# Moving the tile table behind the gather index and the first tile's preparation ahead, in a routed expert kernel with a state-space layer

### What does this kernel compute?

```python
x = u                                     # 16 x 512 tokens of 256 features
xn = layernorm(x)
# _L0_attn_ref: y = scan(xn @ B_w.T) @ C_w.T + D * xn      (state dimension 64)
# _L0_ffn_ref:
num = einsum('bsd,ed->bse', inputs, waff)
aff = num / (x_norm * w_norm[None, None, :] + 1e-09)
cap = floor(S * sigmoid(aff.mean() - affinity_threshold))      # then clipped to 4..S
tcr = one_hot(argmax(softmax(aff)), E)                         # the token's expert, E = 8
ecr = (ranks < cap)                                            # top cap tokens of each (batch, expert)
masks = moveaxis(tcr * ecr, -1, 0)
def body(acc, expert):                                         # summed over the 8 experts
    W1e, b1e, W2e, b2e, me = expert
    xi = inputs * me[..., None]
    h = gelu(xi @ W1e + b1e, approximate=False)
    return acc + (h @ W2e + b2e)
out = x + attn(xn) + ffn(xn)
```

### What does the change do?

Seven edits of order. The table of experts per tile (`tile_expert`) is made after the gather index, under a semaphore of its own. GpSimd clears the gather buffers earlier and gathers four tiles, not three, before it adds up the zero rows. Zero rows 4 and 5 run on TensorE earlier, their copies later. TensorE loads tile 0's weight address ahead of its rows, and turns tile 1's rows in the middle of `up` of tile 0. ScalarE takes up tiles 0 and 1 one search pass earlier each, and splits tile 1's rows in the middle of `hidden` of tile 0. VectorE takes `largest` and the low parts of units 10 and 11 at other places; the bounds and scales of units 12 to 15 move to TensorE's step 2 and behind `drained(1, 1)`; `kept` moves behind `h_parts(2, 0)`; `out_scales` is done in two halves.

```diff
 # GpSimd
-            for m in range(3):
+            for m in range(4):
                 gates = rows_in(m, m, gates)
             for e in range(E):
                 add_zero_row(e)
...
-            for m in range(3, 5):
-                gates = step(m, m % 4, gates)
+            gates = out_and_base(-2, 0, 2, 0, gates)
+            gates = step(4, 0, gates)
 # ScalarE
-                act.wait_ge(s["g_pe"], (6, 6, 7, 8)[i])
+                act.wait_ge(s["g_pe"], (7, 7, 7, 8)[i])
...
                 if n == 5:
+                    act.wait_ge(s["wsum_ok"], EARLY + 2)
+                    act.wait_ge(s["scales_ok"], 1)
+                    step(0, 0)
                     zero_rows(2)
                     zero_rows(3)
-                if n == 6:
-                    act.wait_ge(s["wsum_ok"], UNITS)
-                    act.wait_ge(s["scales_ok"], 1)
-                    step(0, 0)
-                if n == 8:
+                if n == 7:
                     step(1, 1)
...
             def step(j, p):
-                if isinstance(j, int) and j in (3, 4):
+                if isinstance(j, int) and j == 0:
+                    hidden(0, lambda: split_x(1, 1))
+                elif isinstance(j, int) and j in (3, 4):
 # TensorE
             zero_row(3)
+            zero_row(4)
             tokens_of(0)
-            zero_row(4)
+            zero_row(5)
             for g in range(1, 4):
                 tokens_of(g)
             zero_row(6)
-            zero_row(5)
             zero_row(7)
...
                 if first == 0:
+
                     pe.wait_ge(s["rows_ok"], 1)
                     pe.wait_ge(s["base_ok"], B)
-                    pe.wait_ge(s["g_out"], PAIRS // 2)
-                up(j, p)
-                if first == 0:
-                    late_bounds()
+                    pe.wait_ge(s["g_out"], 1)
+
+                    def second_rows():
+                        pe.wait_ge(s["g_out"], 2)
+                        rows_t(1, 1, 0)
+                    up(0, 0, first_weights, second_rows)
+                else:
+                    up(j, p, up_weights(j))
...
                 if first > 0:
                     down(j - 1, 1 - p)
+                if first == 2:
+                    late_bounds()
...
+            first_weights = up_weights(0)
             rows_t(0, 0, 0)
 # VectorE
             v.tensor_copy(idx_all, iv).then_inc(s["idx_ok"], 1)
-            for n in (14, 12, 13):
-                largest(n)
+
+            tc = tcmp.rearrange("p (j e) -> p j e", e=E)
...
+            v.tensor_copy(tile_expert[:, :], te_f).then_inc(s["tiles_ok"], 1)
...
             tile_scales()
+            largest(14)
             x_low(0, 0)
-            largest(15)
+            largest(12)
+            largest(13)
+
+            x_low(1, 1)
+
+            dve.wait_ge(s["wsum_ok"], EARLY + 3)
+            h_parts(0, 0)
             low_part(10, raw[2])
             low_part(11, raw[3])
-
-            x_low(1, 1)
-            h_parts(0, 0)
-            late_scales()
             x_low(2, 0)
+
+            dve.wait_ge(s["wlo_ok"], EARLY)
             h_parts(1, 1)
-            out_scales()
+            largest(15)
+            link(v.memset(inv_out[:, E // 2:E], 1.0))
+            out_scales(0, E // 2, EARLY)
             drained(0, 0)
             x_low(3, 1)
-            kept()
             h_parts(2, 0)
             drained(1, 1)
+            late_scales()
+            kept()
+
+            dve.wait_ge(s["f_yr"], 2)
+            out_scales(E // 2, E, EARLY + 1)
             kept_places()
             x_low(4, 0)
             h_parts(3, 1)
```

More of the change, by code:

```diff
@@ L226, in moe_ssm_kernel @@
             "low_ok", "dve_chain", "r_pool", "bmax_ok", "bmax_out", "bmax_in", "bmax_used", "scales_ok",
-            "xnorm_ok", "xroot_ok", "gelu_ok", "aff_ok", "affsum_ok", "rows_t", "aff_t", "rows_ok", "oh_ok", "counts_ok", "exp_ok",
+            "xnorm_ok", "xroot_ok", "gelu_ok", "aff_ok", "affsum_ok", "rows_t", "aff_t", "rows_ok", "oh_ok", "counts_ok", "exp_ok", "counts_used", "tiles_ok",
             "search", "key_hi_ok", "hi_found", "key_lo_ok", "lo_found", "places_ok", "plane_used", "idx_ok",
@@ L399, in _ @@
                 last.then_inc(s["dx_ok"], 1)
+            for i in range(8):
+                pool.wait_ge(xn_out[i], 16)
+            pool.wait_ge(s["y_ok"], B)
+            for p in range(2):
+                g.memset(xg[p], 0.0).then_inc(s["cleared"], 1)
             pool.wait_ge(s["low_ok"], 1)
@@ L415, in _ @@
             gx, gb, sc = [s["gx0"], s["gx1"]], [s["gb0"], s["gb1"]], [s["sc0"], s["sc1"]]
[L417 to L421, removed]
             pool.wait_ge(s["cleared"], 2)
@@ L629, in split_x, with hidden @@
                              scale=XS).then_inc(s["f_xhi"], 1)
-            def hidden(j):
+            def hidden(j, between=None):
                 e = act.value_load(tile_expert[0:1, bass.ds(j, 1)], min_val=0, max_val=E - 1)
@@ L640, in hidden @@
                     ins.then_inc(s["f_gelu"], 1)
+                    if qt == 1 and between:
+                        between()
             def step(j, p):
-                if isinstance(j, int) and j in (3, 4):
+                if isinstance(j, int) and j == 0:
+                    hidden(0, lambda: split_x(1, 1))
+                elif isinstance(j, int) and j in (3, 4):
                     hidden(j)
@@ L746, in zero_row @@
                 if e == 4:
-                    pe.wait_ge(s["places_ok"], 1)
+                    pe.wait_ge(s["counts_used"], 1)
                 for c in range(C):
@@ L801, in late_bounds @@
                 for n in range(EARLY, UNITS):
-                    last = bound(n, ps_bu1[:, (n - EARLY) * P:(n - EARLY + 1) * P])
+                    last = bound(n, ps_num[:, (n - EARLY) * P:(n - EARLY + 1) * P])
                 last.then_inc(s["bound_ok"], 1)
@@ L822, in rows_t, with up_weights, up @@
                 last.then_inc(s["f_xt"], 1)
-            def up(j, p):
+            def up_weights(j):
                 e = pe.value_load(tile_expert[0:1, bass.ds(j, 1)], min_val=0, max_val=E - 1)
-                w0 = pe.snap(e * (2 * UW))
+                return pe.snap(e * (2 * UW))
+            def up(j, p, w0, between=None):
                 pe.wait_ge(s["f_xlo"], j + 1)
@@ L847, in down @@
                     pe.wait_ge(s["wlo_ok"], E + j + 1)
-                if isinstance(j, int) and j == 1:
-                    pe.wait_ge(s["wscale_ok"], EARLY + 1)
+                if isinstance(j, int) and j < 2:
+                    pe.wait_ge(s["g_out"], 3 + j)
                 for h in range(2):
@@ L864, in _ @@
             pe.wait_ge(s["idx_ok"], 1)
+            pe.wait_ge(s["tiles_ok"], 1)
             pe.wait_ge(s["wlo_ok"], E)
@@ L868, in step @@
                 first = j if isinstance(j, int) else PEEL
-                if first == 0:
-                    pe.wait_ge(s["g_out"], 2)
-                if first not in (3, 4):
+                if first not in (0, 3, 4):
                     rows_t(j + 1, 1 - p, k + p)
@@ L898, in _ @@
                     step(i * 2 + p, p, i)
-            up(NT - 1, 0)
+            up(NT - 1, 0, up_weights(NT - 1))
             down(NT - 2, 1)
@@ L975, in late_scales @@
                 dve.wait_ge(s["bound_ok"], EARLY + 1)
-                scale_from(EARLY, LATE, ps_bu1[:, 0:LATE * P])
+                scale_from(EARLY, LATE, ps_num[:, 0:LATE * P])
             def low_part(n, src):
@@ L1147, in _ @@
             link(v.tensor_tensor(n_e, ps_bu0[:, 0:E], w9[:, 0:E], ALU.subtract))
-            link(v.scalar_tensor_tensor(out=adj, in0=adj, scalar=float(W), in1=n_e, op0=ALU.mult, op1=ALU.add))
+            v.scalar_tensor_tensor(out=adj, in0=adj, scalar=float(W), in1=n_e, op0=ALU.mult, op1=ALU.add).then_inc(s["counts_used"], 1)
+            dve.wait_ge(s["counts_used"], 1)
             link(v.tensor_tensor(pos4.rearrange("p (e t) -> p e t", e=E), scan_e.rearrange("p (e t) -> p e t", e=E),
@@ L1190, in _ @@
                 places(g)
[L1192 to L1198, removed]
             group_out, found_in = ps_num[:, 0:4 * NS], part(work, TE, 4 * NS)
@@ L1212, in _ @@
             v.tensor_copy(idx_all, iv).then_inc(s["idx_ok"], 1)
-            for n in (14, 12, 13):
-                largest(n)
+            tc = tcmp.rearrange("p (j e) -> p j e", e=E)
+            link(v.tensor_tensor(tc, iota_f[:, 0:NT].rearrange("p (j a) -> p j a", a=1).to_broadcast([P, NT, E]),
+                                 t_incl.rearrange("p (a e) -> p a e", a=1).to_broadcast([P, NT, E]), ALU.is_ge))
+            te_f = part(work, 2 * TE + NS, NT)
+            link(v.tensor_reduce(te_f, tc, AX.X, ALU.add))
+            link(v.tensor_scalar(te_f, te_f, float(E - 1), None, ALU.min))
+            v.tensor_copy(tile_expert[:, :], te_f).then_inc(s["tiles_ok"], 1)
             def kept():
@@ L1264, in tile_scales, with out_scales @@
                 power_of_two(h_scale[:, :], small[:, 48:56], E, exp_h[:, :])
[L1266 to L1269, removed]
```

(10 more changed lines are left out.)

### What does the profiler show before the change?

One profiled execution on the slowest core, in us unless ns is written; L12 is line 12 of the kernel. 1 busy time (PEld: TensorE's weight loads), 2 busy tenths in 40 slices (PEclk: granted clock), 3 DMA queues, 4 the chain that ended last, 5 costly groups with the idle time before them and its releaser, 6 DMA issues.

```text
span 646.5 us, 15995 instructions
## 1 busy us (share of the span) xinstructions
PE 588.1 (91%) x4597; PEld 497.1 (77%) x4598; DVE 502.5 (78%) x971; ACT 339.4 (52%) x637; POOL 460.3 (71%) x629
## 2 busy tenths in 40 slices
PE   2988878997788989988999999999999999999994
PEld 1655556665677878877898989898898989898983
DVE  5789989997999598869778676767676777767673
ACT  4876859834957935633535353535343444444440
POOL 1999987950068726888878888887777787878463
PEclk9988868869888999999999999999999999999998
DMA  8995766718310205341222122222112112210100
GB/s 308 411 374 151 250 249 192 261 69 261 130 34 18 68 15 182 117 132 56 78 66 81 56 65 81 72 68 77 52 47 71 58 44 73 73 45 28 50 30 2
DMA packets 33587, 72.63 MB, mean 112 GB/s; under 512 B 6519, under 2 KB 19088, under 8 KB 33552
## 3 DMA queue, kind: packets, MB, share of 16 engines
q1 hardware_dynamic: 21488, 46.67, 20.5%
q0 software_dynamic: 11232, 25.20, 12.8%
q10 hardware_dynamic: 832, 0.31, 0.3%
HBM read 50.64 MB, written 27.00 MB: 120 GB/s over the span
## 4 chain that ended last, share of the span: by engine, by line
PE 63%; DVE 14%; issue 8%; ACT 7%; POOL 4%; DMA 2%; DVEq 0%; ACTq 0%; POOLq 0%; SPq 0%
PE ps_bu L860 8%; PE ps_bu L861 8%; PE ps_bu L862 8%; PE ps_t L836 4%; PE ps_t L837 4%; PE ps_t L838 4%; PE ps_y L838 4%; PE ps_y L837 4%; PE ps_y L836 4%; ACT area L525 2%; POOL out L452 2%; PE ps_y L707 2%; PE ps_bu L750 2%; PE ps_bu L693 2%; PE ps_t L750 1%
## 5 line engine op out<-in xcount | busy, mean ns | idle before, releaser
L860 PE MATMUL ps_bu<-area,ring 128*128 x624 | 170.1, 273 | 1.8 <-issue 1.7
L861 PE MATMUL ps_bu<-area,ring 128*128 x624 | 170.1, 273 | 0.0
L862 PE MATMUL ps_bu<-area,ring 128*128 x624 | 170.1, 273 | 0.0
L1295 DVE SCALAR_TENSOR_TENSOR ring<-ring,h_scale 128x512 f16<-128x512 f32 x156 | 118.3, 758 | 5.5
L638 ACT ACTIVATE ring<-ps_t,b1t,inv_in 128x256 f32<-128x256 f32 x156 | 79.4, 561 | 55.8 <-PE ps_t L838 50.8
L452 POOL DMA_INDIRECT out<-ring,idx_b x78 | 95.5, 1224 | 18.3 <-issue 13.5
L462 POOL DMA_INDIRECT work<-base_rows,idx_b x78 | 90.8, 1164 | 17.9 <-issue 15.2
L437 POOL DMA_INDIRECT work<-xn_rows,idx_x x78 | 84.2, 1079 | 26.5 <-issue 21.5
L1304 DVE SCALAR_TENSOR_TENSOR ring<-ps_bu,inv_out,work 128x256 f32<-128x256 f32 x78 | 34.1, 479 | 75.8 <-PE ps_bu L862 73.9
L638 ACT ACTIVATE ring<-ps_y,b1t,inv_in 128x256 f32<-128x256 f32 x156 | 79.4, 562 | 21.4 <-PE ps_y L838 20.8
L836 PE MATMUL ps_t<-work,area 128*128 128x256 f16 x312 | 86.2, 276 | 3.7 <-issue 3.1
(11 more groups left out here) (272 smaller groups left out, 1076.3 us busy)
## 6 DMA issues: line engine op xcount, KB each, us to landing
ring<-L_ffn_W SPq DMA_DIRECT2D x14, 1024.0 KB, 6.4
xn_rows<-area SPq DMA_DIRECT2D x8, 1024.0 KB, 8.9
base_rows<-area SPq DMA_DIRECT2D x8, 1024.0 KB, 6.8
area<-L_attn_u SPq DMA_DIRECT2D x7, 1024.0 KB, 18.1
work<-L_ffn_W SPq DMA_DIRECT2D x4, 1024.0 KB, 5.5
area<-L_ffn_W SPq DMA_DIRECT2D x2, 1024.0 KB, 5.6
work<-xn_rows,idx_x POOLq DMA_INDIRECT x78, 2.8
work<-base_rows,idx_b POOLq DMA_INDIRECT x78
```

The lines of the kernel that those rows point to most:

```text
L860: t.matmul(dst, hh, wh, start=(c == 0), stop=False)
L861: t.matmul(dst, hh, wl, start=False, stop=False)
L862: last = t.matmul(dst, hl, wh, start=False, stop=(c == C - 1))
L1295: v.scalar_tensor_tensor(out=hlo[p][:, cs], in0=h32[:, cs], scalar=h_scale[:, bass.ds(e, 1)], in1=hhi[p][:, cs], op0=ALU.mult, op1=ALU.sub ...
```

### How fast was the old version?

| | before |
|---|---|
| median of 3 runs | 648.55 us |
| the profiled execution's own time | 648.28 us |
| its span in the profile | 646.5 us |
| TensorE busy | 588.1 us (91%) |
| VectorE busy | 502.5 us (78%) |
| ScalarE busy | 339.4 us (52%) |
| GpSimd busy | 460.3 us (71%) |
| mean granted TensorE clock | 0.948 of full |

### What did the forecast say?

VectorE's unshortened chain through `kept` and `kept_places` to TensorE's `kept_slots` was taken as the bound. 648.55, minus 0.6 for earlier `kept_slots`, plus 1 for later x_low of tile 4, gave 649.0 us; range 644.5 to 653.

### What happened to the run time?

Change in run time: +0.47%.

| | before | after |
|---|---|---|
| median | 648.97 us (13 runs, 646.95 to 650.79) | 652.00 us (13 runs, 648.19 to 654.91) |
| the profiled execution's own time | 648.28 us | 651.56 us |
| its span in the profile | 646.5 us | 649.7 us |
| TensorE busy | 588.1 us | 588.5 us |
| VectorE busy | 502.5 us | 501.2 us |

The ratio is 1.0047, 95% interval 1.0028 to 1.0067: the change costs 3.0 us, 0.47%. The busy times of TensorE and VectorE differ by 0.4 and 1.3 us; what differs is mainly waiting.

The account below looks back on a forecast made before the run.

Parts of the forecast that it names:

- the head start: At tile 0's `up` on TensorE: starts near 190.4 us, 6.5 us earlier; TensorE, ahead by 5 us, waits about 6 at `kept_rows`.
- the likeliest of the three bands: Whole kernel's time within 0.5% of before, chance 0.5; faster or slower by over 0.5% had 0.25 each.
- The start of the first tile: Tile 0's first `up` on TensorE: from 196.88 us to near 190.4, 6.5 us earlier.
- The gather index: With the 3.4 us tile table moved behind it, the index ends near 181.5 us instead of 184.06.
- Why the head start gives no shorter time: VectorE from index to `kept_slots`: about 49 us of work, not shortened; about 1 us small operations and 5 us idles added.
- 648.55 - 0.6 + 1: Whole kernel: time before, less `kept_slots` 0.6 us earlier, plus x_low of tile 4 about 1 us later: 649.0 us.
- the later arm: Tile 4's rows on TensorE: `down(2)` (5.2 us) delays them from 238 to about 239.5 us, x_low by about 1 us.
- some matmuls may run at half clock: TensorE after its idle stretch of about 6 us at `kept_rows`: some matmuls may run at half clock; no size given.

### Why was the prediction right: the head start is given back at `kept_rows`?

**The outcome.** The forecast was 649.0 us, no change, range 644.5 to 653, with 0.5 on a time within 0.5% of before (648.55 us then, the median of the first three runs). The measured time is 652.0 against 648.97 us, a ratio of 1.0047 (1.0028 to 1.0067). It lies inside the range and just inside the half per cent, but it is a real loss, and the forecast was 3 us too low. That it fell into the likeliest of the three bands is in part luck: the interval reaches to 0.67%, over the edge of the band.

**The main cause.** `kept`, which turns the outcome of the search into a mask, was moved on VectorE behind `h_parts(2, 0)`, `drained(1, 1)` and the late scales. It ends at 233.2 us instead of 229.3. TensorE runs its list in order, so it stood 6.0 us before `kept_rows` and could not begin `down` of tile 2, and behind that the turning of tile 4's rows. That delayed x_low of tile 4 by 2.3 us and the first result by 2.5 us (246.6 to 249.1). GpSimd's scatters and gathers start with the first result and are a closed chain up to 293 us, so the delay arrives as 3.2 us at `down` of tile 7 (the gather at its end took 7.62 us instead of 6.91) and as 3.2 us in the span. Putting `kept` back alone in the changed kernel gave 648.5 us; moving it alone in the kernel before gave 653.8 against 648.75 us; moving only the buffer that the first of these also had to move gave 652.1. So the rest of the change, with its earlier start, is not seen in the time where `kept` comes early (648.5 us) and is worth about 2 us by medians where it comes late (652.0 against 653.8, with intervals that overlap).

**The start of the first tile** was forecast 6.5 us earlier; it is 7.4 us earlier (189.50 against 196.88). The gather index was forecast at 181.5 and ended at 181.35. These terms held, and the time did not fall.

**Why the head start gives no shorter time** was argued from VectorE: it has some 49 us of work between the index and `kept_slots` and the change does not shorten it. This held: by the profile VectorE was busy for 48.0 us in this stretch before and 50.7 after. VectorE ends `kept_places` at 239.5 us, where 239.5 was forecast (before 240.1), and the forecast of `kept` (233.5) and of TensorE's wait (6 us) met 233.2 and 6.0.

**The step that failed** is the sum, "648.55 - 0.6 + 1". Two arms meet at x_low of tile 4: VectorE's own, 0.6 us earlier, and the rows of tile 4 by way of TensorE, turned 3.3 us later (241.08 us instead of 237.74). Before, VectorE came last and the rows had about 1.1 us to spare (an estimate: x_low could start 1.27 us after their turning, as it does after the change, so at 239.0, and it started at 240.07). The later arm decides, and the 0.6 of the other may not be taken off; VectorE shows it, idle for 2.82 us before x_low. And the later arm was mis-sized: tile 4's rows were forecast at 239.5 us. `down` of tile 2 was put in at 5.2 us; it took 7.04 to its end and 6.9 to the turning of the rows, because its first fifteen matmuls followed at 0.21 us each and the rest at 0.11. The granted clock of 227 to 245 us is 0.81. The prediction named this ("some matmuls may run at half clock") and gave it no price. With TensorE kept busy by 48 unneeded matmuls during the wait, the clock of that stretch was 1.00, `down` of tile 2 took 5.4 us and the kernel 649.2 us. So of the loss, the slow clock is the larger part by medians (2.8 of 3.0 us) and about half by the traces' first result (1.2 of 2.5 us, in a run where `kept` ended 0.4 us later). The rest of those 2.8 us is not explained. In the kernel before with `kept` moved, which has no head start to set against it, the order alone cost 3 us, and the slow clock 2.5 more by medians (651.3 and 653.8 us, with intervals that overlap).

In the Trainium skill, the page "TensorE: Matmul & The Clock Gate" ("What's actually happening") says that the array's clock is passed or halved by how busy the engine has been, with two states, 2.4 and 1.2 GHz. The trace agrees: 0.21 and 0.11 us per matmul of 256 columns, about a factor of two, with a 6.0 us wait ahead and a granted clock of 0.50 from 232 to 236 us and 1.00 from 238 us on.

**What the prediction did not see** may lie in GpSimd. With its four gathers ahead of the zero rows, its eight additions took 9.5 us beside VectorE's splits; with the old order of gathers put back in the changed kernel they took 3.4 and 4.1 us, the low parts of two weight units on VectorE 4.6 us instead of 5.5, and the kernel 650.0 us (ratio to before 1.0017, 0.9992 to 1.0041, which overlaps that of the change, so that the gain is not shown by the times). Part of these differences is not the order: with the changed order and a first `up` at full clock the additions took 8.1 and the low parts 5.1 us. How much of the 2 us is due to GpSimd, and how much to TensorE's wait being split in two, so that `down` of tile 2 ran at full clock, isn't settled.

The Trainium skill's page "SBUF — State Buffer" ("SBUF: two separate sides") says that VectorE and GpSimd share one pair of ports which an instruction holds to its end, and that a VectorE operation with two SBUF inputs contends for it with a GpSimd operation that reads SBUF. The low parts have two SBUF inputs and the additions read SBUF; 5.54 us with additions beside them for 3.4 of it, against 4.61 with none, for the same two operations, agrees.

### What carries over to other kernels?

An engine with an in-order list can lose all it gains from an earlier start if an instruction further down waits for another engine's chain: look for the first wait that grows, and for what stands behind it in the list, before adding up what was saved. Where two arms meet, take the later one; never add the gain of one to the loss of the other. And price a wait of TensorE twice, as the wait and as the slow matmuls after it; if the wait can't be removed, fill it. Splitting it does not by itself avoid them: with the old order of gathers 3.7 us of TensorE's wait came earlier, and slow matmuls followed there instead, where a later wait of 1.7 us took them up.

### What did the runs show of the hardware?

- Filling a 6 us wait of TensorE with 48 matmuls that nobody reads made the changed kernel 2.8 us faster (652.0 to 649.2 us), with the granted clock of the stretch up from 0.81 to 1.00.
- After a wait of 3.7 us before `kept_rows` the clock had fallen as well (`down` 6.65 us); after 1.7 us, and after 0.7 us with matmuls before it, it had not (5.4 us). The length of the last wait does not decide it alone: in the kernel before, the granted clock was 0.50 from 242 to 244 us, behind a single wait of 1.87 us before `kept_slots`, and after the change it stayed full behind one of 2.08 us at 210 us.
- The same code ran at different clocks in two executions: the first `up` of the changed kernel had 15 matmuls at the half clock in one trace and none in another (4.5 and 2.8 us for its first 24 matmuls).
- A cast of 39 columns took 2.14 us beside GpSimd's addition and memsets, and 0.18 us without them. GpSimd's addition of 256 columns took 1.19 us on average beside VectorE's splits (9.49 us for 8) and 0.84 us beside a reduction and an idle stretch (3.35 us for 4).
- In eight traces with spans from 646.3 to 651.5 us, everything after `down` of tile 7 took 346.8 or 346.9 us: the whole spread arises before 305 us.
